# Attention with shifted key blocks, GpSimd masks, and maxima in 64-row halves

**Profile.** One profiled execution on the slowest core, in us unless ns is written; L12 is line 12 of the kernel. 1 busy time (PEld: TensorE's weight loads), 2 busy tenths in 40 slices (PEclk: granted clock), 3 DMA queues, 4 the chain that ended last, 5 costly groups with the idle time before them and its releaser, 6 DMA issues.

```text
span 197.8 us, 3600 instructions; the slowest of 8 cores (189.1 to 197.8 us)
## 1 busy us (share of the span) xinstructions
PE 173.4 (88%) x1311; PEld 125.4 (63%) x1311; DVE 128.4 (65%) x284; ACT 83.5 (42%) x176; POOL 73.0 (37%) x78
## 2 busy tenths in 40 slices
PE   7458999979999999999499999899993899996693
PEld 2146888657777776688266776666762576775571
DVE  6698589899857831879338998669484013038763
ACT  2166824224416231825115455496860545641110
POOL 8585894662690100045034200095800044102330
PEclk9955999999999999999958999999999589999999
DMA  5998805237700483799547587995478700000002
GB/s 98 329 343 285 316 15 157 60 99 142 111 7 2 109 167 85 111 139 136 126 152 133 108 163 119 285 276 117 175 122 167 115 1 3 0 3 2 0 0 106
DMA packets 15265, 24.14 MB, mean 122 GB/s; under 512 B 2704, under 2 KB 7952, under 8 KB 15248
## 3 DMA queue, kind: packets, MB, share of 16 engines
q1 hardware_dynamic: 15248, 23.92, 52.4%
HBM read 18.11 MB, written 5.77 MB: 121 GB/s over the span
## 4 chain that ended last, share of the span: by engine, by line
PE 48%; SPq 16%; DVE 15%; DMA 13%; issue 5%; ACT 1%; DVEq 0%
PE ps L963 18%; PE ps L1042 8%; DMA query_stack<-q_parts 7%; PE ps L1015 5%; PE ps L1075 5%; PE ps L1102 4%; SPq L508 4%; DMA k_parts<-low 3%; DMA v_all<-x 3%; SPq L493 3%; DVE small L749 3%; SPq L491 2%; SPq L530 2%; PE ps L1050 2%; DVE swapped L781 1%
## 5 line engine op out<-in xcount | busy, mean ns | idle before, releaser
L678 ACT ACTIVATE probs<-ps 128x384 f32<-128x384 f32 (+3 forms) x88 | 43.1, 522 | 46.1 <-PE ps L1050 31.8
L818 DVE TENSOR_REDUCE max_parts<-ps 128x1 f32<-128x512 f32 x64 | 36.4, 584 | 14.9 <-PE ps L1015 8.8
L1042 PE MATMUL ps<-query_stack,key_stack 113*128 113x512 f32 (+7 forms) x128 | 37.0, 367 | 8.7 <-DMA query_stack<-q_parts 4.6
L1015 PE MATMUL ps<-k_high,q_diag 128*128 128x512 f32 (+2 forms) x96 | 35.9, 408 | 1.8 <-DVE max_parts L818 1.4
L963 PE MATMUL ps<-xT,w_hl 128*128 128x512 f32 (+1 forms) x144 | 35.0, 377 | 0.0
L1042 PEld LDWEIGHTS ps<-query_stack,key_stack 113*128 113x128 f32 x128 | 23.4, 202 | 11.5 <-DMA query_stack<-q_parts 4.9
L963 PEld LDWEIGHTS ps<-xT,w_hl 128*128 128x128 f32 x144 | 24.2, 196 | 3.1
L963 PE MATMUL ps<-w_hl,xT 128*128 128x512 f32 x96 | 26.2, 402 | 0.0
L1015 PEld LDWEIGHTS ps<-k_high,q_diag 128*128 128x128 f32 x96 | 18.8, 198 | 8.1 <-DVE max_parts L818 3.1
L568 POOL TENSOR_TENSOR rot<-rot,tables 128x512 f32<-128x512 f32 (+1 forms) x9 | 10.9, 1211 | 33.6 <-DVE swapped L773 33.6
L1075 PE MATMUL ps<-probs,v_all 128*32 128x96 f32 (+7 forms) x512 | 21.4, 299 | 0.0
(11 more groups left out here) (100 smaller groups left out, 232.1 us busy)
## 6 DMA issues: line engine op xcount, KB each, us to landing
key_stack<-k_parts SPq DMA_DIRECT2D x16, 256.0 KB, 5.0
v_all<-x SPq DMA_DIRECT2D x4, 512.0 KB, 7.2
k_parts<-k_high SPq DMA_DIRECT2D x8, 256.0 KB
k_parts<-low SPq DMA_DIRECT2D x8, 256.0 KB
key_stack<-k_parts SPq DMA_DIRECT2D x16, 128.0 KB, 5.1
probs<-wv SPq DMA_DIRECT2D x1, 1024.0 KB, 10.8
query_stack<-q_parts SPq DMA_DIRECT2D x16, 64.0 KB, 5.0
raw_end<-wo SPq DMA_DIRECT2D x1, 1024.0 KB, 7.1
```

Of the source, the lines that this page charges most:

```text
L678: nc.scalar.activation(probs_of[b % 2][:, probs_at(u):probs_at(u) + cols], score_bank(g, u)[:, 0:cols], ACT.Exp, scale=SCALE).then_inc(exp ...
L818: nc.vector.tensor_reduce(max_parts[:, i - NB // 2, a:a + 1], src, AX.X, ALU.max).then_inc(max_read, 1)
L1015: last = mm(bank, q_diag[:, g % 2, i].rearrange("p h q -> p (h q)"), k_high[:, g // 2 % 2, a * CHUNK:a * CHUNK + n], start=True, stop=not ...
L1042: mm(bank[:, at:at + cols], key_stack[rows, s, pair, j * P:(j + 1) * P], query_stack[rows, s, pair, :, j * OWN:NQ], start=at == 0, stop=Fa ...
```

**Timings so far.**

| what | us |
|---|---|
| median of 3 runs (lowest, highest) | 200.23 (199.93, 201.24) |
| profiled execution's own time | 199.56 |
| its span, slowest core (all cores) | 197.8 (189.1 to 197.8) |
| TensorE matmul (PE) busy | 173.4 (88%), 1311 matmuls |
| VectorE (DVE) busy | 128.4 (65%), 284 |
| ScalarE (ACT) busy | 83.5 (42%), 176 |
| GpSimd (POOL) busy | 73.0 (37%), 78 |
| chain that ended last | PE 48%, SyncE's queue 16%, DVE 15%, DMA 13% |

**Computes.**

```python
# x: (2, 1024, 512) f32;  H = 32 heads of HD = 16;  E = 8 experts, rank 16, top 2
def attn(x):                                  # x is already layer-normed
    q, k, v = (x @ wq), (x @ wk), (x @ wv)    # each (2, 1024, 32, 16)
    q, k = rotary(q), rotary(k)               # pairs (x0, x1) -> (x0*c - x1*s, x0*s + x1*c)
    scores = einsum('bqhd,bkhd->bhqk', q, k) / 4
    scores = where(causal, scores, finfo.min)
    return einsum('bhqk,bkhd->bqhd', softmax(scores), v).reshape(b, s, d) @ wo

def ffn(x):                                   # x is already layer-normed
    combine = normalised_top2(softmax(x @ W_router.T))
    h = einsum('nd,erd->ner', x, A_stack) * combine[..., None]
    return x @ W_base.T + b_base + 2.0 * einsum('ner,eor->no', h, B_stack)

x = x + attn(layernorm(x))
x = x + ffn(layernorm(x))
```

**Modification.** The whole attention stage is rewritten around another order of the tokens. `...` marks what is left out.

- Each core's token sequence is shifted by 0 to 3 positions, so that its own queries are at every fourth place and one mask holds for all cores.
- Scores: the stack's rows are 2 heads x 3 parts x 16 + 1 = 97, Q is zero in the other head's columns, and there is no mask matmul. After `exp`, GpSimd sets hidden probabilities to zero (`mask`, one select of both blocks' diagonal parts for each batch of two blocks).
- Maxima: a matmul takes 64 rows, so two groups go to two banks from two halves of the rows; the mask is added in the maximum (`tensor_tensor_reduce`), and not by a matmul.
- Rotation: VectorE multiplies the PSUM bank by cosine and sine in one operation of 1024 elements a partition (Q in two of 512), shuffles the second product, and GpSimd adds (3 of 12 on VectorE). No copy of the bank by ScalarE, no cosine product on GpSimd.
- Output: V's columns are ordered so that outputs and sums of two groups alternate; masked copies on ScalarE and two `scalar_tensor_tensor` on VectorE merge them, and there is no selection matmul.
- Loads: weights and x are laid out by the host in the order of the partitions; 4 loads for a group's stacks and 2 for its row of maxima, and 2 stacks in place of 3.
- A new `PLAN`, other banks, and 24 + 14 warm-up matmuls in place of 15.

```diff
 def max_scores(...):                       # per group g before, per two groups d after
-    last = mm(bank, q_diag[:, g % 2, i].rearrange("p h q -> p (h q)"), k_high[:, g // 2 % 2, a * CHUNK:a * CHUNK + n],
-              start=True, stop=not diagonal)
-    if diagonal:
-        last = mm(bank[:, n - P:n], ident_b[:], mask_q[:], start=False, stop=True)
-    last.then_inc(max_filled, 1)
+    for a_group in range(2):
+        rows = slice(P // 2 * a_group, P // 2 * (a_group + 1))
+        mm(ps[:, MAX_BANK[k % 2][a_group], 0:n], q_diag[rows, d % 2, i].rearrange("p h q -> p (h q)"),
+           k_high[rows, d, a * CHUNK:a * CHUNK + n], start=True, stop=True).then_inc(max_filled, 1)
 def maxima(g, i, a):
-    if len(key_parts(i)) == 1:
-        nc.vector.tensor_reduce(neg_max[:, g, i:i + 1], src, AX.X, ALU.max, negate=True).then_inc(max_read, 1)
-    else:
-        nc.vector.tensor_reduce(max_parts[:, i - NB // 2, a:a + 1], src, AX.X, ALU.max).then_inc(max_read, 1)
+    if (i, a + 1) in MAX_PIECES:
+        nc.vector.tensor_reduce(max_parts[:, g, i - NB // 2:i - NB // 2 + 1], src, AX.X, ALU.max).then_inc(max_read, 1)
+        return
+    ...
+    nc.vector.tensor_tensor_reduce(junk[:, k % 2, 0:n], src, max_mask[:, CHUNK - n:CHUNK], 1.0, before, ALU.add, ALU.max,
+                                   maxes[:, g, i:i + 1]).then_inc(max_read, 1)
 def key_scores(g, u):
     ...
-    mm(bank[:, at:at + cols], key_stack[rows, s, pair, j * P:(j + 1) * P], query_stack[rows, s, pair, :, j * OWN:NQ],
-       start=at == 0, stop=False, skip_group_check=True)
-    ...
-    last = mm(bank[:, at:at + cols].rearrange("p (h q) -> p h q", h=heads)[:, :, 0:OWN], mask_k[:], ident_q[:, 0:heads],
-              start=False, stop=j == blocks_here[-1], skip_group_check=True)
+    last = mm(bank[:, at:at + cols], stack[0:SROWS, s, pair, j * P:(j + 1) * P],
+              stack[0:SROWS, s, pair, S + 2 * OWN * j:],
+              start=at == 0, stop=(pair, j) == (pairs[-1], js[-1]), skip_group_check=True)
+def mask_later(g, b):                      # GpSimd, between exp and PV
+    pool.wait_ge(exp_done, max(score_turn[g, u] for u in range(NU) if UNITS[u][0] == b) + 1)
+    ...
+    nc.gpsimd.affine_select(both, both, [[0, 2], [0, GH], [PER_BATCH, OWN]], ALU.is_ge, 0.0, base=PER_BATCH - 1,
+                            channel_multiplier=-1).then_inc(masked, 1)
 def times_v(g, b):
-    pe.wait_ge(exp_done, score_turn[g, mine[-1]] + 1)
+    pe.wait_ge(masked, value_turn[g, b] + 1)
-def read_projection(kind, d, c):           # ScalarE
-    nc.scalar.copy(rot[:, r % 2, 0:n], ps[:, shared_bank(kind, d, c), 0:n]).then_inc(proj_read, 1)
+def rotate_products(kind, d, c):           # VectorE, from PSUM
+    ...
+    last = nc.vector.tensor_tensor(mine, bank.unsqueeze(1).broadcast_to([P, 2, CHUNK]), tables_k[:, c], ALU.mult)
-def times_sine / times_cosine / (add_rotated: all on VectorE)
+def add_rotated(kind, d, c):               # GpSimd for 9 of 12
+    nc.gpsimd.tensor_tensor(mine[:, 0], mine[:, 0], mine[:, 2], ALU.add).then_inc(rotated, 1)
 def diagonal(...):
-    nc.vector.tensor_scalar(q_diag[:, g % 2, :, h], q_high..., head_of[...], None, ALU.mult)        # 32 of 256 elements
+    nc.vector.tensor_scalar(dst, src, of_pair[pair], None, ALU.mult)      # pair 1: 4 of 512 elements
+    nc.scalar.activation(dst, src, ACT.Identity, scale=of_pair[pair])     # pair 0: 4, on ScalarE
-def select(step):                          # TensorE
-    last = mm(bank[:, k, cols], sel[:, k, a], out_raw[:, (2 * d + a) % OUTS, cols], start=a == 0, stop=a == 1)
 def copy_output(g, t0, t1):                # ScalarE, even groups
-    nc.scalar.copy(out_raw[:, g % OUTS, cols], ps[:, O_BANK[g], cols]).then_inc(out_copied, 1)
+    nc.scalar.activation(sums[:, 0, g // 2 % 2, cols], ps[:, O_BANK[g], cols], ACT.Identity, scale=half_a)
+    nc.scalar.activation(sums[:, 1, g // 2 % 2, cols], ps[:, O_BANK[g], cols], ACT.Identity, scale=half_b).then_inc(out_copied, 1)
+def merge(g, t0, t1):                      # VectorE, odd groups
+    nc.vector.scalar_tensor_tensor(bottom_sum, out_bank, half_a, bottom_sum, ALU.mult, ALU.add).then_inc(dve_step, 1)
+    nc.vector.scalar_tensor_tensor(top_sum, out_bank, half_b, top_sum, ALU.mult, ALU.add).then_inc(merged, 1)
 def divide(step):
-    nc.vector.tensor_tensor(att[:, d, cols], selected(...)[:, 0, cols], rec[:, cols], ALU.mult).then_inc(shared_read, 1)
+    link(nc.vector.stream_shuffle(rec[:, cols], sums[:, 1, d % 2, cols], other_half))
+    link(nc.vector.reciprocal(rec[:, cols], rec[:, cols]))
+    nc.vector.tensor_tensor(sums[:, 0, d % 2, cols], sums[:, 0, d % 2, cols], rec[:, cols], ALU.mult).then_inc(divided, 1)
-def load_stacks(g):  8 loads (2 halves x keys, queries x pair of parts, single part)
+def load_stacks(g):  4 loads (keys, queries x pair of parts, single part)
-STACKS = 3
-WARM_UP = 15
+STACKS = 2
+WARM_UP = 24                               # and warm 3, warm 9, warm 2 in the plan
```

More of the change, by code:

```diff
@@ L55 @@
 MASKED = -1e30
-BATCHES = ((0, 1), (2, 3), (4, 5), (6, 7))
-WARM_UP = 15
-COSINES_ON_DVE = 3
-FINISHED_BY = (1, 3)
[L62 to L96, removed]
@@ new lines, in order @@
+    def order(name):
+        return [s[1:] for s in plan if s[0] == name]
+    items = [s[:3] for s in plan if s[0] in ("K", "Q") and s[3] == 0]
+    turn_of = {s: r for r, s in enumerate(items)}
+    weight_pieces = order("W")
+    weight_turn = {piece: k for k, piece in enumerate(weight_pieces)}
+    assert order("W low") == weight_pieces
+    assert order("mult") == order("swap") == order("add") == order("high") == order("low") == items
+    step_turn = {m: k for k, m in enumerate(order("M"))}
@@ new lines, in preln_block @@
+    piece_turn = {m: k for k, m in enumerate(order("reduce"))}
+    assert list(piece_turn) == [(2 * d + a, i, b) for d, i, b in step_turn for a in range(2)]
+    score_turn = {s: k for k, s in enumerate(order("S"))}
+    assert order("exp") == order("S")
+    value_turn = {s: k for k, s in enumerate(order("PV"))}
+    assert order("mask") == order("PV")
+    copied_turn = {s: k for k, s in enumerate(order("O"))}
+    merged_turn = {s: k for k, s in enumerate(order("merge"))}
+    divided_turn = {s: k for k, s in enumerate(order("divide"))}
@@ L219, in preln_block @@
+    assert order("att high") == order("divide") == order("att low")
+    rows_turn = {s[0]: k for k, s in enumerate(order("rows"))}
+    assert order("negate") == order("rows")
+    shared = [s for s in plan if s[0] == "rows" or (s[0] == "V" and s[2] == 0) or (s[0] in ("K", "Q") and s[3] == 0)]
+    shared = [s[:3] if s[0] in ("K", "Q") else s[:2] for s in shared]
     with ExitStack() as ctx:
@@ L312, in score_bank @@
+        q_low_parts = nc.dram_tensor("q_low_parts", [KT, P, 2 * NQ], F32).ap()
+        T_BANK, SCORE_BANK, MAX_BANK, WARM_BANK = (0, 1, 4), (0, 1), ((4, 5), (2, 6)), 5
+        O_BANK = [7] * (GROUPS - 1) + [3]
+        WO_BANK, BASE_BANK = (4, 5), (0, 1)
         def score_bank(g, u):
             return ps[:, SCORE_BANK[score_turn[g, u] % len(SCORE_BANK)]]
-        def probs_at(u):
-            return sum(unit_columns(v) for v in range(u) if UNITS[v][0] == UNITS[u][0])
-        shared_banks = [SHARED_BANK[k % 2 if k < alone else 0] for k in range(len(shared))]
+        shared_banks = [int(bank) for bank in SHARED_BANKS.split()]
@@ L359, in preln_block, with probs_of @@
         y_psum, y_ready, y_stored = sem("y_psum"), sem("y_ready"), sem("y_stored")
[L361 to L367, removed]
-                    at += 2 * seen_by(item[0])
+        LOADS = 4
+        def probs_of(b, blocks, at):
+            first = probs_at[b % 2] + P * at
+            return probs[:, first:first + P * blocks]
         def tiles_of(step):
@@ L373, in tiles_of, with diag_of, diag_read @@
             return d, range(t0, t1), slice(t0 * P, t1 * P)
+        def diag_of(d, pair):
+            dst = q_diag[:, d % 2, :, 2 * pair:2 * pair + 2].rearrange("p i h q -> p i (h q)")
+            return dst, high_of("Q", d, 0).bitcast(F32).rearrange("p (i n) -> p i n", i=NB)
+        def diag_read(d):
+            return 2 * (max(k for (e, _, _), k in step_turn.items() if e == d - 2) + 1)
         def end_piece(k):
@@ new lines, in load_stacks, with load @@
+                slot_free(sp, g)
+                if g == 1:
+                    sp.wait_ge(weight_low, len(weight_pieces))
+                rows = slice(P // 2 * (g % 2), P // 2 * (g % 2 + 1))
+                def load(at, n, cols, src):
+                    sp.dma_start(stack[at:at + n, s, :, cols].bitcast(F32), src).then_inc(stack_loaded[s], 16)
+                keys, queries = slice(0, S), slice(S, S + 2 * NQ)
+                load(0, 4 * HD, keys, k_parts[d, rows].rearrange("(k r) a n -> (r a) k n", k=PAIRS))
@@ L503, in load_rows @@
-                for half in range(2):
-                    row = HALF * half + SROWS - 1
-                    for hh in range(2):
```

(101 more changed lines are left out.)

810 lines of the change are left out of this document (368 added, 442 removed), and 3 rows, old and new, of the table UNITS.

**Forecast.** The prediction took TensorE to bound the kernel where the change acts: 200 us less 31 us (masks 16, selections 7, halved maxima 8) and less 1 us gave 168 us, range 159 to 181.

**Outcome.** New time over old: 1.146, so slower.

The changed kernel takes 229.98 us (median of 10 runs, 226.85 to 234.06) beside 200.41 us for the one before on the same chips: a ratio of 1.146, 95% interval 1.139 to 1.152. It is 30 us slower where 32 us faster was forecast. In some executions the cores of a die show a lower granted clock and the time is some per cent longer: the medians are of all runs, the ratios compare runs without that.

The account below looks back on a forecast made before the run.

Parts of the forecast that it names:

- shorter issue of the stack loads: Loads of the groups' stacks: issuing them in less time was to give 1 or 2 us back.
- the maxima's matmuls become pairs whose two overlap, 8 us: TensorE's maxima matmuls (35.9 us busy): pairs on different row halves overlap, freeing up to 18 us busy, taken as 8 us.
- The masks "as 0.1 us each (16 us)": TensorE: removing 160 mask matmuls, 19.6 and 14.9 us busy, saves 0.1 us each at real pace, 16 us.
- The selections "as 7 us": TensorE: removing the selection matmuls, 8.1 us busy, saves 7 us at real pace.
- the total as forecast: VectorE: loses about 11 and 17 us, gains about 15 and 6 us, and ends near 120 us, below TensorE.
- Its maxima: VectorE's maxima: keep 51 us if the fused add and maximum costs what a reduction does, 0.58 us for 512 columns.
- The rival that was named: Fused maximum costs twice a reduction, GpSimd's selects queue behind additions, both delay TensorE: about 203 us; slower by over 1%: 0.04.
- The part ahead of the projections: Start of the kernel: about 23 us of chained small steps before the first projections, hardly touched by the change.

**Why the prediction was wrong.**

**The main cause of the measured outcome is the order of the loads in SyncE's list, which the prediction took for a small gain.** It counted TensorE's work and closed with "shorter issue of the stack loads gives 1 or 2 us back"; it had no term for a wait for a load. With two steps of SyncE's list moved, and nothing else, the changed kernel went from 230.0 to 212.3 us: 17.7 of the 30 us (16 us by the ratios to the kernel before, 1.146 and 1.065). Two holes caused it. Two 2 KB rows of maxima were issued behind 3.4 MB of weights and landed 12 us later, ScalarE's whole list stood behind them, and TensorE was idle for 7.2 us; with the weights moved behind the rows this hole was gone and the kernel took 221.8 us. And group 4's stack loads stood behind a row that could only be written once group 3's scores were done, which left TensorE idle for 11.6 us; with these loads moved ahead of that row this hole was gone and the kernel took 223.1 us. The row has to wait that long since the change has two stacks where there were three. The diff showed the smaller ring, and the new `PLAN` the place of the loads.

**TensorE's clock, which no term of the sum had.** The granted clock's mean fell from 0.94 to 0.82 on the slowest cores. On the slowest core it was 1.0 from 15 to 114 us. Behind that it was 0.53, 0.50 and 0.69 in the three 20 us stretches from 120 us on, where the kernel before had 1.00 and 0.83 in the first two. At 0.5 six output-layer products took 2.56 us, at 1.0 before 1.48 us. That the holes alone hold the clock down was refuted: with the weights on ScalarE's queue and group 4's loads moved TensorE had no idle stretch over 2.4 us left, it was busy 9.5 to 10 of each 10 us from 130 to 150 us, and the clock was 0.50 all the same (218.8 us). How much of the 30 us the clock costs by itself, and what ends such a stretch, wasn't isolated. The Trainium skill ("TensorE: Matmul & The Clock Gate", What's actually happening) says that "the default state is throttled, and activity releases the throttle". On the slowest core the fall agrees with that (TensorE busy 9.8 of 10 us from 100 us on at a clock of 1.00, then 7.5 at 0.83 from 110 us and 4.05 at 0.56 from 120 us); the run with the weights on ScalarE's queue shows that a high busy share at half clock isn't by itself a release.

**That the maxima's matmuls become pairs whose two overlap, 8 us.** The overlap is real, two starts 3 ns apart, and its value is negative. The weight load isn't hidden when full-row and 64-row matmuls change: from a projection product's start to a pair's took 326 ns, with full rows 232 ns, and the way back 423 against 230 ns for 512 columns. With full-row matmuls in place of the pairs (which read both groups' rows, so that this measures the time alone) the kernel was 7 us faster (212.3 to 205.2 us), 3.6 us of it before the last projection, where the clock was full on most cores.

**The masks "as 0.1 us each (16 us)".** The kernel before without its 160 mask matmuls is 4.8 us faster, not 16. The prediction said itself that busy time holds latency, and then still took 100 ns; the next start comes 40 ns after a mask matmul's. That is a term three times too large.

**The selections "as 7 us".** Not tried by itself. In the kernel before the next start comes 215 ns after a selection's (median of 40), which gives about 8 us as an estimate.

**VectorE and GpSimd: the total as forecast.** VectorE ends at 119.1 us busy (120 said). Its maxima didn't keep their 51 us but took 57: for 512 columns the fused add and maximum takes 0.72 us and 0.08 us more for reading the accumulator, beside 0.68 us for a plain maximum. The 0.58 us that the prediction read as the price of 512 columns is a mean over 128 to 512 columns; for 512 it was 0.68 us before, too. GpSimd's selects take 457 ns, and TensorE's weight loads waited 2.4 us for them in all. The rival that was named, a fused maximum at twice the price, played no part; the outcome came from a way that wasn't named.

**Why nothing of the gain is seen.** The part ahead of the projections, which the prediction took as hardly touched, became 2.7 us longer; its cause wasn't isolated. From the first projection product of K to the last projection the median core took 82.3 us before, 79.4 us before without the masks, 79.8 us after and 76.2 us with full-row maxima: in that stretch the masks are worth 3 us and the pairs cost 3.6 us. After it loads and the clock weigh most. With both steps of SyncE's list moved and full rows the kernel is still 5 us slower than before (205.2 us, ratio 1.027), although it has 160 masks and the selections less. Two score banks in place of three may be part of it: four banks from group 5 on gave 4.6 us, with intervals that overlap a little, and a run with three wasn't made. The rest stays open: a hole of up to 6 us for group 4's loads is left in that kernel, with the clock at 0.50 behind it, and the run without that wait wasn't made, since every order tried put the 3.4 MB beside the stack loads. A third stack, which the memory would have to hold, wasn't tried either.

**What to carry to other kernels.**

Before summing what a change takes off the bounding engine, follow each small load that an in-order engine waits for: what stands ahead of it in its queue, and which buffer has to come free before the issuing engine gets past it. A ring cut from three to two makes each load wait for an earlier group to finish, and everything behind it in the queue with it. Price a short matmul by the distance to the next start, not by its busy time, and price row-tiled matmuls between full-row ones with both changes of shape.

**What the runs showed of the hardware.**

- The next start comes 40 ns after a mask matmul's, while its record says 218 to 234 ns on average; 160 of them cost 4.8 us.
- Two 64-row matmuls on different halves of the rows start 3 ns apart, and the changes to and from full rows cost more than the pair saves: 1.09 us with a pair of 512 columns, 0.92 us with two full-row matmuls, both at the full clock.
- Rows of 2 KB landed in 12 us behind 3.4 MB on the same queue, and in 7.3 us with these on another queue (one place in each trace).
- A half clock can last tens of us with TensorE busy all the time: 0.50 from 130 to 150 us with 10.00 and 9.50 of 10 us busy.
- Cores of one program and one run differ, and their clocks with them: 192.6 us at a mean clock of 0.938 and 205.1 us at 0.864.
